# Own load buffers for graphs 2 and 3, and the first blocks of W on ScalarE's queue, in a two-layer graph network kernel

**Profile.** One profiled execution on the slowest core, in us unless ns is written; L12 is line 12 of the kernel. 1 busy time (PEld: TensorE's weight loads), 2 busy tenths in 40 slices (PEclk: granted clock), 3 DMA queues, 4 the chain that ended last, 5 costly groups with the idle time before them and its releaser, 6 DMA issues.

```text
span 2100.6 us, 52723 instructions
## 1 busy us (share of the span) xinstructions
PE 2057.8 (98%) x14614; PEld 1142.0 (54%) x14614; DVE 1815.8 (86%) x4642; ACT 1139.2 (54%) x2097; POOL 1360.3 (65%) x2190
## 2 busy tenths in 40 slices
PE   4899999999999999999999999999999999999998
PEld 2455555555555555555555555555555555555554
DVE  5988888888888888888888888888888888888885
ACT  6555555555555555555555555555555555555553
POOL 3666666666666666666666666666666666666662
PEclk9999999999999999999999999999999999999999
DMA  4011111111111111111111111111111111111010
GB/s 148 30 35 35 44 34 35 39 39 34 35 44 34 35 44 34 35 36 42 34 35 44 34 35 40 38 35 34 44 34 35 44 34 35 39 39 34 35 37 21
DMA packets 58344, 82.11 MB, mean 39 GB/s; under 512 B 6736, under 2 KB 23120, under 8 KB 58320
## 3 DMA queue, kind: packets, MB, share of 16 engines
q1 hardware_dynamic: 58320, 81.82, 12.1%
HBM read 48.24 MB, written 33.55 MB: 39 GB/s over the span
## 4 chain that ended last, share of the span: by engine, by line
PE 97%; issue 1%; DMA 1%; DVE 0%; ACT 0%; POOL 0%; SPq 0%; DVEq 0%; POOLq 0%
PE ps_c L314 48%; PE ps_y L314 31%; PE ps_c L303 3%; PE ps_c L304 3%; PE ps_c L305 3%; PE ps_t L303 3%; PE ps_t L305 3%; PE ps_t L304 3%; PE ps_a L424 1%; DMA adj_t<-in_adj_dram 0%; PE ps_p L397 0%; PE ps_p L396 0%; PE ps_y L332 0%; DMA raw_w<-in_W_dram 0%; PE ps_d L343 0%
## 5 line engine op out<-in xcount | busy, mean ns | idle before, releaser
L878 POOL TENSOR_TENSOR x1b<-x,b_all 128x512 f32<-128x512 f32 x128 | 162.8, 1271 | 215.6 <-DVE x L613 215.6
L475 ACT ACTIVATE hn_hi<-h,nm,sc 128x1024 f16<-128x1024 f32 x128 | 158.8, 1241 | 243.4 <-POOL nm L925 243.4
L498 ACT ACTIVATE P_hi<-ps_p 128x128 f16<-128x128 f32 x128 | 35.5, 278 | 442.9 <-PE ps_t L305 436.7
L895 POOL TENSOR_TENSOR rd<-u,neg_half 128x2 f32<-128x2 f32 x128 | 137.8, 1077 | 211.9 <-DVE u L661 211.9
L460 ACT ACTIVATE h<-z 128x512 f32<-128x512 f32 x256 | 161.3, 630 | 190.0 <-DVE z L592 189.8
L314 PE MATMUL ps_c<-w1l,t1h 128*128 128x512 f16 x1024 | 262.8, 379 | 0.0
L314 PE MATMUL ps_c<-w1h,t1l 128*128 128x512 f16 x1024 | 262.8, 379 | 0.0
L314 PE MATMUL ps_c<-w1h,t1h 128*128 128x512 f16 x1024 | 262.4, 378 | 0.0
L865 POOL TENSOR_TENSOR scr<-x1b,xh 128x512 f32<-128x512 f32 x128 | 258.4, 2019 | 0.0
L592 DVE SCALAR_TENSOR_TENSOR z<-ps_c,dn,b_all 128x512 f32<-128x512 f32 x256 | 188.1, 735 | 75.6 <-PE ps_c L314 75.6
L314 PE MATMUL ps_y<-w2h,t2h 128*128 128x512 f16 x1024 | 241.9, 379 | 2.4 <-issue 2.4
(11 more groups left out here) (132 smaller groups left out, 5501.7 us busy)
## 6 DMA issues: line engine op xcount, KB each, us to landing
x_t<-in_x_dram SPq DMA_DIRECT2D x128, 256.0 KB, 2.7
out_dram<-out_t SPq DMA_DIRECT2D x128, 256.0 KB, 2.0
adj_t<-in_adj_dram SPq DMA_DIRECT2D x128, 64.0 KB, 1.8
raw_w<-in_W1T_dram SPq DMA_DIRECT2D x4, 512.0 KB, 6.9
raw_w<-in_W2T_dram SPq DMA_DIRECT2D x8, 256.0 KB, 8.2
raw_w<-in_W_dram SPq DMA_DIRECT2D x4, 256.0 KB, 4.2
b_all<-in_b_dram SPq DMA_DIRECT2D x2, 256.0 KB, 6.5
b_all<-in_b_dram SPq DMA_DIRECT2D x1, 512.0 KB, 9.9
```

Source lines behind the costliest of these rows:

```text
L475: act.activation(hn_hi[:, :], h[:, :], ACT.Identity, bias=nm2[:, m:m + 1], scale=sc2[:, m:m + 1])\
L878: pool.tensor_tensor(x1b[:, :], x1[:, a % 2, :], b2_all[:, :], ALU.add).then_inc(s_x1b, 1)
L895: pool.tensor_tensor(rd0[:, m, :], u0[:, m, :], neg_half[:, :], ALU.pow).then_inc(s_pp0, 1)
```

**Timings so far.**

| | before |
|---|---|
| time, median of 3 runs | 2103.12 us (2102.39 to 2107.64) |
| profiled execution, its time | 2102.7 us |
| its span in the trace | 2100.6 us |
| TensorE busy | 2057.8 us (98%) |
| VectorE busy | 1815.8 us (86%) |
| GpSimd busy | 1360.3 us (65%) |
| ScalarE busy | 1139.2 us (54%) |
| share of TensorE in the chain that ended last | 97% |
| adj load, x load: issue to landing | 1.8 us, 2.7 us |
| W, W1T, W2T block: issue to landing | 4.2 us, 6.9 us, 8.2 us |

**Computes.**

```python
# x: (128, 128, 512), adj: (128, 128, 128)
h = relu(layernorm(x))
A_hat = adj + eye; d = A_hat.sum(-1) ** -0.5
x = x + einsum('bij,bjf->bif', A_hat * d[:, :, None] * d[:, None, :], h @ W + b)

h = relu(layernorm(x))
def hypergraph_conv(v, Wk, bk):
    H = (adj != 0); w = adj[:, 0, :]
    Dn = 1 / (H @ w); Be = 1 / H.sum(axis=1)          # 0 where the sum is 0
    return Dn * (H @ (Be * (H^T @ (v @ Wk^T)))) + bk
g = layer_norm(relu(hypergraph_conv(h, W1, b1)), gamma, beta)   # 512 -> 1024
out = hypergraph_conv(g, W2, b2) + x                            # 1024 -> 512
```

**Modification.** Graphs 2 and 3 get buffers of their own for x and adjacency, with semaphores of their own, and their loads are issued among the weights without a wait. Blocks 0 and 1 of W are issued by ScalarE's queue, the rest stays with SyncE, where the loads of graph 1 come ahead of gamma, beta and b. In SyncE's steps the load of x now comes ahead of the store. The unrolled steps are written out one by one. In them the operations on graphs keep their order within every engine; the pieces of the work on weights are cut at other blocks: the row of beta as 2 and 6 blocks around graph 0's product with W instead of 4 and 4, the split of W as 1 and 3 instead of 2 and 2 on VectorE, that of W1 as 1 and 3 instead of 2 and 2, and that of W2 as 7 and 1 on ScalarE and 3, 1, 3 and 1 on VectorE, instead of pairs. The steps in the loop hold the same operations of the four computing engines as before. The diff is cut: the removed code of the steps and the wrappers that hold one operation each are left out.

```diff
-        adj_t = sb("adj_t", [128, 2, N])
+        adj_t, adj_first = sb("adj_t", [128, 2, N]), sb("adj_first", [128, 2, N])
...
-        x_t = sb("x_t", [128, 2, DIN])
+        x_t, x_first = sb("x_t", [128, 2, DIN]), sb("x_first", [128, 2, DIN])
...
+        def own_buffer(g, i):
+            return isinstance(i, int) and g in (2, 3)
+        def adj_of(g, i):
+            return (adj_first if own_buffer(g, i) else adj_t)[:, g % 2, :]
+        def x_of(g, i):
+            return (x_first if own_buffer(g, i) else x_t)[:, g % 2, :]
+        def load_sem(sems, g, i):
+            shared, own = sems
+            return (own if own_buffer(g, i) else shared)[g % 2]
+        def wait_load(eng, sems, i, g):
+            shared, own = sems
+            if own_buffer(g, i):
+                eng.wait_ge(own[g % 2], 16)
+            else:
+                eng.wait_ge(shared[g % 2], i * 8 + 16 * (g // 2 + (1 if g < 2 else 0)))
...
+            def next_adj(g, i=0):
+                if not isinstance(i, int) or g < NG:
+                    used_by = g - 4 if isinstance(i, int) and g in (4, 5) else g - 2
+                    wait(sp, s_at, i, used_by)
+                    wait(sp, s_rs, i, used_by)
+                    load_adj(g, i)
+            def next_x(g, i=0):
+                if not isinstance(i, int) or g < NG:
+                    used_by = g - 4 if isinstance(i, int) and g in (4, 5) else g - 2
+                    wait(sp, s_h0, i, used_by)
+                    wait(sp, s_h0h, i, used_by)
+                    wait(sp, s_base0, i, used_by)
+                    load_x(g, i)
+            def store(g, i=0):
+                if live(g, i):
+                    wait(sp, s_out, i, g)
+                    sp.dma_start(out[bass.ds(i + g, 1), :, :].rearrange("g n f -> n (g f)"), out_t[:, g % 2, :])\
+                      .then_inc(s_st[g % 2], 16)
...
-            load_adj(0, 0)
-            load_x(0, 0)
-            load_weight(0, raw_w0, W)
+            load_adj(0)
+            load_x(0)
+            load_weight(0, raw_w0, W, range(2, KI))
+            load_adj(1)
+            load_x(1)
             for col, src in ((gam, gamma), (bet, beta)):
                 sp.dma_start(col[:, :], src).then_inc(s_small, 16)
             load_row(b_all, b, s_b)
-            load_adj(0, 1)
-            load_x(0, 1)
-            load_weight(1, raw_w1, W1T)
-            load_weight(2, raw_w2, W2T)
+            load_weight(1, raw_w1, W1T, range(KI))
+            load_adj(2)
+            load_x(2)
+            load_weight(2, raw_w2, W2T, range(KH))
+            load_adj(3)
+            load_x(3)
             load_row(b2_all, b2, s_rows)
             load_row(b1_all, b1, s_rows)
+            next_adj(4)
+            next_adj(5)
+            next_adj(6)
+            next_x(4)
+            next_adj(7)
+            next_x(5)
+            store(0)
+            next_adj(8)
+            next_x(6)
+            store(1)
+            next_adj(9)
+            next_x(7)
+            store(2)
             def step(i, k):
-                e, a, o = k + 2, k, k - 3
-                if not isinstance(i, int) or 0 <= e < NG - 2:
-                    wait(sp, s_at, i, e)
-                    wait(sp, s_rs, i, e)
-                    load_adj(i, e + 2)
-                if live(o, i):
-                    wait(sp, s_out, i, o)
-                    sp.dma_start(out[bass.ds(i + o, 1), :, :].rearrange("g n f -> n (g f)"), out_t[:, o % 2, :])\
-                      .then_inc(s_st[o % 2], 16)
-                if not isinstance(i, int) or 0 <= a < NG - 2:
-                    wait(sp, s_h0, i, a)
-                    wait(sp, s_h0h, i, a)
-                    wait(sp, s_base0, i, a)
-                    load_x(i, a + 2)
...
-                if at_step(i, k, 0):
-                    beta_row(range(KH // 2))
...
-                if at_step(i, k, 0):
-                    beta_row(range(KH // 2, KH)).then_inc(s_vps, 1)
...
+            weight_sum(0, slice(0, KI))
+            do_AT(0); do_AT(1)
+            weight_sum(1, slice(KI, 2 * KI))
+            do_AT(2); do_ROW(0); do_T0(0); do_DEG(0)
+            beta_row(range(0, 2))
+            do_Y0(0); do_P(0)
+            beta_row(range(2, 8)).then_inc(s_vps, 1)
+            do_AT(3); do_ROW(1)
+            weight_sum(2, slice(2 * KI, 2 * KI + KH))
+            do_T0(1); do_DEG(1); do_T1(0); do_Y0(1); do_P(1); do_Y1a(0); do_AT(4); do_ROW(2); do_Y1b(0)
...
+            for j in range(2):
+                act.dma_start(raw_w0[:, j, :], W[j * 128:(j + 1) * 128, :]).then_inc(s_raw_w[0][j], 16)
...
-                if at_step(i, k, 1):
-                    split_hi(1, raw_w1, w1h, range(0, 2))
...
-                if at_step(i, k, 1):
-                    split_hi(1, raw_w1, w1h, range(2, 4))
...
+            square_sum(0, raw_w0, w0h, range(0, 4))
+            split_hi(0, raw_w0, w0h, range(0, 4))
+            do_rsum(0); do_A_hi(0)
+            square_sum(1, raw_w1, w1h, range(0, 4))
+            do_rsum(1); do_A_hi(1); do_h0(0); do_h0_hi(0)
+            square_sum(2, raw_w2, w2h, range(0, 4))
+            do_t0h(0); do_rsum(2); do_A_hi(2)
+            split_hi(1, raw_w1, w1h, range(0, 1))
+            square_sum(2, raw_w2, w2h, range(4, 8))
+            do_P_hi(0); do_h0(1); do_h0_hi(1)
+            split_hi(1, raw_w1, w1h, range(1, 4))
+            do_xh(0); do_xh_hi(0); do_t0h(1); do_rsum(3); do_A_hi(3); do_t1h(0)
+            split_hi(2, raw_w2, w2h, range(0, 7))
+            do_P_hi(1); do_h0(2); do_h0_hi(2); do_vq(0); do_ha(0)
+            split_hi(2, raw_w2, w2h, range(7, 8))
+            do_xh(1); do_hb(0); do_xh_hi(1); do_t0h(2); do_rsum(4); do_A_hi(4); do_hn_hi(0); do_t1h(1)
...
-                if at_step(i, k, 0):
-                    split_lo(0, raw_w0, w0h, w0l, range(2, 4))
...
-                if at_step(i, k, -2):
-                    split_lo(0, raw_w0, w0h, w0l, range(0, 2))
...
-                if at_step(i, k, 1):
-                    split_lo(1, raw_w1, w1h, w1l, range(2, 4))
...
-                if at_step(i, k, 0):
-                    split_lo(1, raw_w1, w1h, w1l, range(0, 2))
...
+            weight_magnitude(0)
+            widen_beta()
+            weight_scale(0)
+            do_ahat(0)
+            split_lo(0, raw_w0, w0h, w0l, range(0, 1))
+            do_A_lo(0); do_w_hi(0); do_w_lo(0); do_HT(0); do_bn0(0); do_dds(0); do_aggr0(0); do_u0(0)
+            do_ahat(1); do_A_lo(1)
+            weight_magnitude(1)
+            do_w_hi(1); do_cm(0); do_w_lo(1); do_HT(1); do_bn0(1); do_dds(1); do_aggr0(1); do_u0(1)
+            do_h0_lo(0); do_inv(0); do_s_in(0)
+            weight_scale(1)
+            split_lo(0, raw_w0, w0h, w0l, range(1, 4))
+            do_ahat(2); do_base0(0); do_t0l(0); do_HB_hi(0); do_A_lo(2); do_HB_lo(0); do_w_hi(2)
+            split_lo(1, raw_w1, w1h, w1l, range(0, 1))
+            do_cm(1); do_x1(0); do_w_lo(2); do_st1(0); do_HT(2); do_aggr1(0); do_bn0(2); do_dds(2); do_dm(0)
+            do_aggr0(2); do_u0(2); do_h0_lo(1); do_P_lo(0); do_inv(1); do_s_in(1); do_ri(0)
+            weight_magnitude(2)
+            keep_beta_row()
+            do_ahat(3); do_xh_lo(0)
+            weight_scale(2)
+            scale_gamma()
+            do_base0(1); do_t0l(1); do_dn(0); do_HB_hi(1); do_A_lo(3); do_HB_lo(1)
+            split_lo(1, raw_w1, w1h, w1l, range(1, 4))
+            do_t1l(0); do_w_hi(3); do_cm(2); do_x1(1); do_w_lo(3); do_st1(1); do_HT(3); do_aggr1(1); do_bn0(3)
+            do_dds(3); do_dm(1); do_aggr0(3); do_za(0); do_u0(3); do_h0_lo(2)
+            split_lo(2, raw_w2, w2h, w2l, range(0, 3))
+            do_zb(0); do_P_lo(1); do_inv(2); do_s_in(2); do_s2a(0); do_s2b(0); do_ri(1); do_aggr2(0)
...
```

More of the change, by code:

```diff
@@ L170, in bass_adjacency_prenorm_two_layer_gnn_kernel @@
         s_betw, s_vps, s_v = sem("beta_widened"), sem("v_in_psum"), sem("v_ready")
-        s_x = [sem("x_loaded_0"), sem("x_loaded_1")]
-        s_adj = [sem("adj_loaded_0"), sem("adj_loaded_1")]
+        s_x = [[sem(f"{own}x_loaded_{m}") for m in (0, 1)] for own in ("", "first_")]
+        s_adj = [[sem(f"{own}adj_loaded_{m}") for m in (0, 1)] for own in ("", "first_")]
         s_st = [sem("out_stored_0"), sem("out_stored_1")]
@@ L240, in _, with load_adj, load_x, load_weight @@
         def _(sp):
[L241 to L250, removed]
+            def load_adj(g, i=0):
+                sp.dma_start(adj_of(g, i), adj[bass.ds(i + g, 1), :, :].rearrange("g n e -> n (g e)"))\
+                  .then_inc(load_sem(s_adj, g, i), 16)
+            def load_x(g, i=0):
+                sp.dma_start(x_of(g, i), x[bass.ds(i + g, 1), :, :].rearrange("g n f -> n (g f)"))\
+                  .then_inc(load_sem(s_x, g, i), 16)
+            def next_adj(g, i=0):
[16 more added lines that the diff above has]
+                      .then_inc(s_st[g % 2], 16)
+            def load_weight(n, dst, src, blocks):
+                for j in blocks:
                     sp.dma_start(dst[:, j, :], src[j * 128:(j + 1) * 128, :]).then_inc(s_raw_w[n][j], 16)
```

(259 more changed lines are left out.)

804 lines of the change are left out of this document (384 added, 420 removed).

**Forecast.** TensorE is busy in the loop at full clock, so only about the first 60 us can gain: 2.3 + 0.7 + 1.0 = 4.0 us, 0.19%, most of it kept. Forecast 2099.1 us, range 2095.5 to 2103.0.

**Effect.** The kernel needs nearly the same time, 0.24% less.

| | before | changed |
|---|---|---|
| median | 2103.18 us (2100.99 to 2108.56, 10 runs) | 2099.06 us (2097.62 to 2100.63, 10 runs) |
| profiled execution, its time and span | 2102.7 us, 2100.6 us | 2100.63 us, 2098.8 us |
| TensorE busy | 2057.8 us | 2056.1 us |

The ratio is 0.9976 with a 95% interval of 0.9968 to 0.9985: 5.0 us faster (3.2 to 6.7). Timed again beside other kernels on another chip the changed kernel gave 0.9972 (0.9963 to 0.9981).

What follows compares the result with a forecast made beforehand.

Steps and rivals of the forecast that it cites:

- Only the first 60 us can give anything, and what they give is carried to the end once.: Before the loop: only about the first 60 us can gain, as TensorE is busy in the loop; the gain is carried once.
- The early load of graph 2 brings 2.3 us.: TensorE's 4.68 us wait for graph 2's adjacency goes; graph 0's aggregation starts about 21 instead of 23.4 us: 2.3 us.
- The second queue brings 0.7 us.: Loading W on two queues starts the first square sum about 1 us earlier; 0.7 us is kept through scale, split and aggregation.
- The new cuts of the beta row bring 1.0 us.: Two beta blocks instead of four precede graph 0's product with W: 2.8 us less, 1.8 us returning before graph 1's aggregation.
- Most of the gain passes through the waits on VectorE that follow.: After the early gains: most of the 4.0 us should pass VectorE's later waits, as their chains start earlier too.
- VectorE's recut splits and a lower clock may take the gain back, 2104 us.: Strongest counter-case: an extra block before graph 1's and 2's operands on VectorE, clock low longer; 2104 us, no chance of its own.

**Why the prediction was right, and where its steps were not.**

The change made the kernel 5.0 us faster (ratio 0.9976, interval 0.9968 to 0.9985), with a median of 2099.06 us where 2099.1 us was forecast. Two things made the gain, of about equal size. The own load buffers let graph 2's adjacency arrive before the bulk of W2: with the buffers shared again the changed kernel took 2101.98 instead of 2099.27 us. And one semaphore was exchanged: VectorE's high half of graph 2's edge weights waits for DEG of graph 0, which reads that buffer, and no longer for the product P after it. With this exchange alone the kernel before took 2101.69 instead of 2104.29 us. The prediction knew the first and missed the second. (Graph 1's aggregation, named below, is the product of its normalised adjacency with its rows, TensorE's first large piece of work on a graph.)

- **"Only the first 60 us can give anything, and what they give is carried to the end once."** Mostly right. Where graph 6 is worked on, early in the loop, the changed kernel leads by 4.9 us (second traces of both kernels), inside the interval of the measured gain, and the loop adds 0.7 us. But not all is carried to the end: the last store of the changed kernel takes 3.3 to 3.4 us from its issue to the end of the span, against 2.5 us before, in both traces of each, and the cause of this 0.9 us stays open. Where the loop is left, TensorE stops for a time that differs from one execution to the next, so that single traces end 1.8 to 3.5 us apart.
- **"The early load of graph 2 brings 2.3 us."** Right for graph 0, whose aggregation moved from 23.4 to 21.05 us, its last input being VectorE's low half of the normalised rows, as the prediction read it. With the buffers shared again the changed kernel lost 2.7 us. Alone, without the exchanged wait and the new cuts, the loads kept 1.6 us at graph 1's aggregation (36.70 against 38.34 us), and the time did not move clear of noise (ratio 0.9994, interval 0.9985 to 1.0003). The 0.7 us between lies in the first four blocks of the beta row, which took 5.17 us there against 4.49 us; as the same blocks took 4.49 and 5.52 us in two executions of the kernel before, this need not come from the loads.
- **"The second queue brings 0.7 us."** Too large. The first square sum did start 1.5 us earlier (3.46 against 4.93 us), but the fourth, which ends the chain, started at 7.27 instead of 7.56 us. Only 0.29 us reached the sum of squares. With W back on one queue graph 0 started at 20.80 us, not later. The prediction had priced the first of four loads where the last one sets the end. The run with one queue is a single execution.
- **"The new cuts of the beta row bring 1.0 us."** Wrong. With the old cuts and all the rest of the change the kernel took 2099.29 us, no more than with the new ones (2099.27 us). The sum for them had priced two blocks fewer ahead of graph 0's product with W at 2.8 us and two blocks more behind it at 1.8 us. The product started only 1.5 us earlier than with the old cuts (25.90 against 27.36 us), as the slow blocks are the first ones: with the old cuts single matmuls of the row took 1.06 to 1.20 us at first and 0.59 us later, with a granted clock of 1.00 in the windows of both. Why was not found. The two more blocks behind it cost 1.7 us (29.06 to 34.27 against 30.06 to 33.55 us), so nothing is left.
- **"Most of the gain passes through the waits on VectorE that follow."** This step missed the wait that made half of the gain. The prediction had seen that VectorE released graph 1's aggregation at 39.28 us, and did not follow VectorE back. It would have found 5.37 us of idle time ahead of one operation of 0.16 us, with 2.47 us of splitting W1 stuck behind it. The exchange of that wait took graph 1's aggregation from 38.34 to 36.03 us by itself, and with the loads from 36.70 to 33.94 us.
- **"VectorE's recut splits and a lower clock may take the gain back, 2104 us."** Did not happen. From 38 to 50 us the mean granted clock was 1.00 and 0.86 in two traces of the changed kernel, against 0.57 and 0.72 in two of the kernel before, and the stretch from graph 1's aggregation to graph 2's took 14.1 and 14.8 us against 15.8 and 15.3 us. The clock's own share in that was not measured.

So the missed wait, 2.3 to 2.8 us, filled the place of the 0.7 us given to the second queue and the 1.0 us given to the cuts, and the measured gain of 5.0 us is 1 us above the forecast 4.0. That the median hit the forecast to 0.1 us is luck: the difference of the medians, 4.1 us, is smaller than the ratio says.

The shares do not simply add. With the loads and the old wait, the new cuts put only one block of W1 (1.28 us) behind the wait instead of two, and graph 1's aggregation started at 33.60 us, as early as with the new wait. Either remedy does for that stretch; the second one on top brings nothing there. This is one execution, at 2101.68 us, so whether the cuts without the new wait would reach the changed kernel's time stays open. What is shown is that the new wait without the cuts reaches it.

**What to carry to other kernels.**

Before pricing a rewrite, read the waits as closely as the order of work: a semaphore that guards a buffer should be that of its last reader, and a wait for a later event shows in the timeline as long idle time ahead of a tiny operation (5.4 us ahead of 0.16 us here). Where a row says that an engine released the critical one, follow that engine back to its own idle time before giving the gap to something else. Of several loads that a chain needs, price the last, not the first. And do not divide a group's time evenly: the first two blocks of the beta row took 3.55 us here, two later ones 1.8 us.

**What the runs showed of the hardware.**

Where the loop is left, TensorE can stop between matmuls that wait for nothing. In eight of the ten traces of both kernels and their variants it stops 3.2 us after the start of graph 126's transpose, for 1.6 to 2.7 us, and in six of the eight a stretch at the lower clock follows at once. The traces suggest that it lacks instructions there. The DMA view of 1999 to 2002 us shows one packet of instructions, 218 GB/s for 0.075 us or 16 KB, where the loop ends (graph 126's transpose at 2000.18 us) in the first trace of the kernel before, which has no stop:

```profile
DMA  0000000000000008000000000000000000000000
...
q8 instruction: 1, 0.02, 2.1%
```

Each digit is a fortieth of the window, so the load began at 2000.1 us. In the second trace of the kernel before, graph 126's transpose is at 1998.21 us; the view of 1998 to 2001 us has no packet at all, and that of 2001 to 2004 us has this:

```profile
DMA  0000009000000000000000000000000000000000
...
q8 instruction: 1, 0.02, 2.6%
```

There the load began at 2001.5 us, 3.3 us behind the transpose, and TensorE stood still from 2001.46 to 2004.14 us. All ten traces fit this. In the eight with the stop the load began 2.6 to 3.5 us behind the transpose, and TensorE went on 2.2 to 2.7 us after it began; the shortest stop, 1.6 us, is the one whose load began earliest. In the other two, the first trace of the kernel before and the one with the old wait and the new cuts, it began within 0.1 us of the transpose, and there was no stop at that place (the second of them has one of 1.3 us between two matmuls 12 us later, which this does not explain). That TensorE waits for this load is inferred from these times.

The Trainium skill, "Runtime: NRT & Kernel Launch", section "Instruction fetch mechanics", says that instructions are fetched in blocks of 16 KiB, the next while the current one runs, and that the cost of passing from one to the next is mostly hidden. The size agrees with the trace; hidden it is not when the loop is left, 1.6 to 2.7 us. What decides when the load is issued stays open; the same program had it early in one execution and late in another.

The start differs between executions of one program too. The kernel before had a mean granted clock of 0.57 and 0.72 from 38 to 50 us, and its second trace reached graph 6 in the loop 1.8 us earlier than its first, 1.0 us of it in the first four blocks of the beta row (5.52 and 4.49 us). So a single trace of this kernel is not good for differences below 2 us at the loop or behind it.
